# A two-layer adapter kernel on one core: rounded parts for batch 0's last mix columns, a re-laid head, and batch 1's step reordered

**Profile.** The page is one execution under the profiler, slowest core; times in us unless marked ns, Lnnn a source line. Parts: engine busy times, 40 slices in busy tenths (PEclk is TensorE's granted clock), DMA queues, the critical chain, the costliest instruction groups (busy, mean ns, idle before and its releaser), DMA issues.

```text
span 95.0 us, 1702 instructions
## 1 busy us (share of the span) xinstructions
PE 89.1 (94%) x570; PEld 80.1 (84%) x570; DVE 64.0 (67%) x176; ACT 41.4 (44%) x83; POOL 6.4 (7%) x14
## 2 busy tenths in 40 slices
PE   5999999999999999999579999999999999999970
PEld 5998999957866958998479889989988998999960
DVE  0014039699996999979396989678678774358460
ACT  0063235888399738010950780574178013231200
POOL 7400000000007800000000000000000000000000
PEclk9999999999999999999999999999999999999999
DMA  2999999999993989789813910200020020020006
GB/s 42 360 337 320 392 382 417 422 412 417 411 426 119 266 257 386 228 343 336 321 59 103 400 55 0 87 23 0 0 110 7 0 110 0 0 110 3 0 9 212
DMA packets 5854, 18.72 MB, mean 197 GB/s; under 512 B 660, under 2 KB 1940, under 8 KB 4822
## 3 DMA queue, kind: packets, MB, share of 16 engines
q1 hardware_dynamic: 4260, 16.46, 47.1%
q10 hardware_dynamic: 1586, 2.16, 6.3%
HBM read 16.26 MB, written 2.10 MB: 193 GB/s over the span
## 4 chain that ended last, share of the span: by engine, by line
PE 80%; DMA 6%; DVE 5%; SPq 2%; issue 2%; ACT 1%; ACTq 0%; DVEq 0%
PE bank L744 8%; PE bank L894 8%; PE bank L896 8%; PE bank L895 7%; DMA xT<-xT_dram 6%; PE bank L838 5%; PE bank L831 5%; PE bank L901 5%; PE bank L818 4%; PE bank L888 3%; PE bank L841 2%; PE bank L834 2%; PE bank L793 2%; PE bank L873 2%; PE bank L794 2%; PE bank L875 2%
## 5 line engine op out<-in xcount | busy, mean ns | idle before, releaser
L590 DVE TENSOR_TENSOR cond1l<-cond1f,cond1h 128x1024 fp32r<-128x1024 f32 x12 | 14.5, 1223 | 3.3 <-ACT cond1h L349 3.3
L894 PE MATMUL bank<-mix1h,yTh 128*128 128x256 f32 (+1 forms) x52 | 16.2, 312 | 0.0
L896 PE MATMUL bank<-mix1h,yTl 128*128 128x256 f32 (+1 forms) x52 | 16.1, 309 | 0.0
L895 PE MATMUL bank<-mix1l,yTh 128*128 128x256 f32 (+1 forms) x52 | 16.0, 308 | 0.0
L349 ACT CAST cond1h<-cond1f 128x1024 fp32r<-128x1024 f32 x12 | 12.6, 1049 | 0.0
L400 ACT ACTIVATE ex<-lg,top 128x8 f32<-128x8 f32 x8 | 2.4, 303 | 19.4 <-DVE top L526 19.4
L895 PEld LDWEIGHTS bank<-mix1l,yTh 128*128 128x128 f32 x52 | 9.8, 189 | 0.0
L894 PEld LDWEIGHTS bank<-mix1h,yTh 128*128 128x128 f32 x52 | 9.8, 189 | 0.0
L896 PEld LDWEIGHTS bank<-mix1h,yTl 128*128 128x128 f32 x52 | 9.8, 188 | 0.0
L744 PE MATMUL bank<-left,xT 128*128 128x84 f32 x64 | 8.0, 276 | 0.2 <-DMA xT<-xT_dram 0.2
L744 PEld LDWEIGHTS bank<-left,xT 128*128 128x128 f32 x64 | 7.5, 191 | 0.5 <-DMA xT<-xT_dram 0.3
(11 more groups left out here) (109 smaller groups left out, 185.8 us busy)
## 6 DMA issues: line engine op xcount, KB each, us to landing
cond1f<-cond_dram SPq DMA_DIRECT2D x8, 1024.0 KB, 7.2
xT<-xT_dram SPq DMA_DIRECT2D x4, 512.0 KB, 5.9
xn<-xn_dram SPq DMA_DIRECT2D x4, 512.0 KB, 7.6
out_dram<-out_sb ACTq DMA_DIRECT2D x7, 256.0 KB, 2.0
mix1f<-mix_dram SPq DMA_DIRECT2D x1, 784.0 KB, 9.8
head<-head_dram SPq DMA_DIRECT2D x1, 512.0 KB, 4.2
mix1f<-mix_dram SPq DMA_DIRECT2D x1, 512.0 KB, 10.6
head<-head_dram SPq DMA_DIRECT2D x1, 392.0 KB, 3.4
```

Source lines behind the costliest of these rows:

```text
L590: TT(cond1l[p][:, ks], cond1f[b % 3][:, ks], cond1h[p][:, ks].bitcast(fp32), ALU.subtract).then_inc(cond1_lo, 1)
L894: mm(ps, yTh[b % 2][:, k], h[:, k], start=k == 0, stop=False, skip_group_check=True)
L895: mm(ps, yTh[b % 2][:, k], l[:, k], start=False, stop=False, skip_group_check=True)
L896: return mm(ps, yTl[b % 2][:, k], h[:, k], start=False, stop=k == K - 1, skip_group_check=True)
```

**Timings so far.**

| what | value |
| --- | --- |
| median of 3 runs | 97.2 us (97.18 to 97.37) |
| profiled execution: time, span | 96.77 us, 95.0 us |
| TensorE (PE) busy | 89.1 us, 94% of the span |
| VectorE (DVE) busy | 64.0 us, 67% |
| ScalarE (ACT) busy | 41.4 us, 44% |
| transfers | 18.72 MB, mean 197 GB/s |
| granted TensorE clock | 1.00 |

**Reference program.**

```python
def layer0(x):                    # LoRA linear, then a routed low-rank product
    y = x @ W.T + b + 2.0 * (x @ A[adapter]) @ B[adapter]
    gates = softmax over the top 2 of (y @ Wr.T)          # 4 experts
    return x + 4.0 * sum_e gates[e] * (y @ A0[e].T) @ B0[e].T
def layer1(x):                    # weight by batch, then base product and low-rank delta
    y = x @ V[adapter].T
    route = normalised top 2 of softmax(y @ Wg.T)         # 8 experts
    return x + y @ Wbase.T + bbase + sum_e route[e] * (y @ A1[e].T) @ B1[e].T
```

**Modification.** Batch 0's mix part 1 was plain fp32 on `yTf`; it now runs as three passes on rounded parts `yTh[0]`, `yTl[0]`, with a copy on ScalarE and a subtraction on VectorE for them. TensorE's warming products read a built-in zero constant in place of a tile that VectorE cleared. `head` is laid out chunk by chunk, so the first transfer has 580 columns in place of 784, the second 1160 for 1024 and the third 800 for 732. The first pair of `x` comes in two transfers, one a batch, and `q0` of batches 0 and 1 runs batch by batch. The ones in `h0` are set by ScalarE, between its adapter loads, in place of GpSimd. In step b = 1, `finish(0)` goes ahead of `route1(1)`; in step b = 2, the copies of hw1T go ahead of the condition weights' split, on both engines.

```diff
@@ -47,26 +47,26 @@
 
         xT = sb("xT", [P, NB, K, T])
         xn = sb("xn", [T, NB, D])
-        C_BASE = K * Q0
-        C_BIAS = C_BASE + K * D
+
+        C_BIAS = K * (Q0 + D)
         C_ID = C_BIAS + K
         C_TIE0 = C_ID + P
         C_TIE1 = C_TIE0 + E0 * E0
         C_MINE = C_TIE1 + E1 * E1
         C_END = C_MINE + NB
         head = sb("head", [P, C_END])
-        probe0 = head[:, 0:C_BASE].rearrange("p (k q) -> p k q", k=K)
+        chunks = head[:, 0:C_BIAS].rearrange("p (k n) -> p k n", k=K)
+        probe0 = chunks[:, :, 0:Q0]
         bias0 = head[:, C_BIAS:C_ID]
         ident = head[:, C_ID:C_TIE0]
         tie0 = head[:, C_TIE0:C_TIE1]
         tie1 = head[:, C_TIE1:C_MINE]
         mine = head[:, C_MINE:C_END]
-        base0 = head[:, C_BASE:C_BASE + K * D].rearrange("p (k d) -> p k d", k=K)
+        base0 = chunks[:, :, Q0:Q0 + D]
         slots = sb("slots", [1, 2 * NB], i32)
 
         lora = sb("lora", [P, NB, 2 * K * R])
-        warm = sb("warm", [P, D])
-        yTf = warm[:].rearrange("p (k t) -> p k t", k=K)
+        yTf = sb("yTf", [P, K, T])
 
         BROW = (2 * R, 0)
         ROWS = (2 * R + 1, NB * R)
...
@@ -137,8 +137,9 @@
 
         slots_in = sem("slots_in")
         lora_in = [sem(f"lora_in{b}") for b in range(NB)]
-        HEAD = [(0, C_BASE + D), (C_BASE + D, C_BASE + 3 * D), (C_BASE + 3 * D, C_END)]
+        HEAD = [(0, Q0 + D), (Q0 + D, 3 * (Q0 + D)), (3 * (Q0 + D), C_END)]
         head_in = [sem(f"head_in{c}") for c in range(len(HEAD))]
+        x0_in = [sem(f"x0_in{b}") for b in range(2)]
         x_in = [sem(f"x_in{j}") for j in range(NP)]
         xn_in = [sem(f"xn_in{j}") for j in range(NP)]
         up0_in = sem("up0_in")
...
@@ -242,7 +246,8 @@
 
             sp.wait_ge(slots_in, 16)
             load_lora(sp, 1)
-            load_x(0)
+            for b in range(2):
+                sp.dma_start(xT[:, b:b + 1], xT_dram[:, b:b + 1]).then_inc(x0_in[b], 16)
             load_x(1)
             load_lora(sp, 4)
             load_lora(sp, 5)
...
@@ -280,11 +285,8 @@
 
             nc.gpsimd.memset(loraB[:, :, LB[1] + 1:LB[1] + 2 * R], 0.0).then_inc(loraB_pad, 1)
             for u in range(2):
-                nc.gpsimd.memset(h0[u][:], 0.0).then_inc(pads_set, 1)
-            pool.wait_ge(pads_set, 2)
-            for u in range(2):
-                nc.gpsimd.memset(h0[u][:, BROW[u] // R, 0:1], 1.0).then_inc(pads_set, 1)
-            pool.wait_ge(pads_set, 4)
+                nc.gpsimd.memset(h0[u][:], 0.0).then_inc(ones_pad, 1)
+            pool.wait_ge(ones_pad, 2)
             nc.gpsimd.memset(biasf[U0:2 * U0], 0.0).then_inc(pads_set, 1)
             nc.gpsimd.memset(up0l[U0:2 * U0].bitcast(fp32), 0.0).then_inc(pads_set, 1)
             nc.gpsimd.memset(hw0Tb[U0:2 * U0].bitcast(fp32), 1.0).then_inc(pads_set, 1)
...
@@ -301,7 +303,11 @@
             copy = nc.scalar.copy
             act.dma_start(slots[:], slots_dram).then_inc(slots_in, 16)
             act.wait_ge(slots_in, 16)
-            for b in (0, 2, 3):
+            load_lora(act, 0)
+            act.wait_ge(ones_pad, 2)
+            for u in range(2):
+                copy(h0[u][:, BROW[u] // R, 0:1], nc.const_aps.tensor(1.0, (T, 1), fp32)).then_inc(ones_set, 1)
+            for b in (2, 3):
                 load_lora(act, b)
 
             def left_fold(c):
...
@@ -314,7 +320,7 @@
             def h0_copy(u):
                 b0, b1 = UNIT[u]
                 act.wait_ge(x0_done, u + 1)
-                act.wait_ge(pads_set, 4)
+                act.wait_ge(ones_set, 2)
                 for p in range(2):
                     copy(h0[u][:, b0 + p:b1:2], q0_ps[u][:, :, p * (R + 2 * Q0):p * (R + 2 * Q0) + R]
                          ).then_inc(h0_ready, 1)
...
@@ -392,7 +398,7 @@
 
             def yT_copy(b):
                 act.wait_ge(yT_done, b + 1)
-                copy(yTf, yT_ps[:].rearrange("p (k t) -> p k t", k=K)).then_inc(yTf_ready, 1)
+                copy(yTf[:], yT_ps[:].rearrange("p (k t) -> p k t", k=K)).then_inc(yTf_ready, 1)
 
             def exp1(b):
                 act.wait_ge(route1_step, ROUTE1 * b + 1)
...
@@ -434,6 +440,7 @@
             mix_hi(slice(K // 2 * CA, K * CA))
             hw0T_copy(1)
             hw0T_copy(2)
+            copy(yTh[0][:], yT_ps[:].rearrange("p (k t) -> p k t", k=K)).then_inc(yT0_hi, 1)
             y_copy(1)
             half_high(2)
             act.wait_ge(up1_in, 16)
...
@@ -444,8 +451,12 @@
             for b in range(1, NB - 2):
                 if b + 2 in ROUND:
                     x_hi(b + 2)
+                if b == 2:
+                    hwT_hi(b - 1)
+                if b + 2 in ROUND:
                     cond_hi(b + 2, 0)
-                hwT_hi(b - 1)
+                if b != 2:
+                    hwT_hi(b - 1)
                 yT_hi_copy(b)
                 if b + 2 in ROUND:
                     cond_hi(b + 2, 1)
...
@@ -473,7 +484,6 @@
         @block.vector
         def _(dve):
             TT = nc.vector.tensor_tensor
-            nc.vector.memset(warm[:, 0:P], 0.0).then_inc(warm_zero, 1)
             dve.wait_ge(head_in[2], 16)
             nc.vector.tensor_copy(loraB[:, :, BROW[0]:BROW[0] + 2], bias0.rearrange("p (k a) -> p k a", a=1)
                                   .to_broadcast([P, K, 2])).then_inc(loraB_ready[0], 1)
...
@@ -680,6 +690,9 @@
             TT(mix1l[:, tail], mix1f[:, tail], mix1h[:, tail].bitcast(fp32), ALU.subtract).then_inc(mix1_lo[1], 1)
             hw0T_low(1)
             hw0T_low(2)
+            dve.wait_ge(yT0_hi, 1)
+            TT(yTl[0][:], yT_ps[:].rearrange("p (k t) -> p k t", k=K), yTh[0][:].bitcast(fp32), ALU.subtract
+               ).then_inc(yT0_lo, 1)
             x1_pair(1)
             route1(0)
             half_low(2)
...
@@ -687,9 +700,12 @@
             TT(up1l[:], up1f[:], up1h[:].bitcast(fp32), ALU.subtract).then_inc(up1_lo, 1)
 
             for b in range(1, NB - 2):
+                if b == 2:
+                    hwT_lo(b - 1)
                 if b > 1 and b + 2 in ROUND:
                     cond_lo(b + 2, 0)
-                hwT_lo(b - 1)
+                if b != 2:
+                    hwT_lo(b - 1)
                 yT_low(b)
                 if b == 1:
                     x1_pair(2)
...
@@ -698,10 +714,11 @@
                 if b + 2 in ROUND:
                     cond_lo(b + 2, 1)
                     if b == 1:
+                        finish(b - 1)
                         route1(b)
                     x_lo(b + 2)
-                finish(b - 1)
                 if b > 1:
+                    finish(b - 1)
                     route1(b)
                 if b < 3:
                     x1_half(3, b - 1)
...
@@ -721,14 +738,14 @@
         def _(pe):
             mm = nc.tensor.matmul
 
-            pe.wait_ge(warm_zero, 1)
+            zeros = nc.const_aps.tensor(0.0, (P, P), fp32)
             for _ in range(WARM):
-                mm(bank[5][:, 0:P], warm[:, 0:P], warm[:, 0:P], start=True, stop=True)
+                mm(bank[5][:, 0:P], zeros, zeros, start=True, stop=True)
 
             def fold_chunk(kf):
                 pe.wait_ge(head_in[(0, 1, 1, 2)[kf]], 16)
                 for kc in range(K):
-                    last = mm(fold_ps[kc // 2][:, kc % 2], base0[:, kf, kc * P:(kc + 1) * P], head[:, kf * Q0:kf * Q0 + P],
+                    last = mm(fold_ps[kc // 2][:, kc % 2], base0[:, kf, kc * P:(kc + 1) * P], chunks[:, kf, 0:P],
                               start=kf == 0 and kc % 2 == 0, stop=kf == K - 1, skip_group_check=True)
                     if kf == K - 1 and kc % 2:
                         last.then_inc(fold_done, 1)
...
@@ -737,7 +754,7 @@
                 u = 0 if b < 2 else 1
                 at = slice(0, R + Q0) if b % 2 == 0 else slice(R, R + Q0 + R)
                 to = slice(0, R + Q0) if b % 2 == 0 else slice(R + Q0, W0)
-                pe.wait_ge(x_in[b // 2], 16)
+                pe.wait_ge(x0_in[b] if b < 2 else x_in[b // 2], 16)
                 pe.wait_ge(leftA_ready[b], 1)
                 for k in ks:
                     pe.wait_ge((left_rest if u else left_first)[k // 2], 1)
...
@@ -882,6 +899,7 @@
                 pe.wait_ge(y_ready, b + 1)
                 if b == 1:
                     pe.wait_ge(yTf_ready, 1)
+                    pe.wait_ge(yT0_lo, 1)
                 if b >= 2:
                     pe.wait_ge(yT_lo, b - 1)
                 for k in range(K):
...
@@ -922,10 +940,8 @@
             for kf in range(K):
                 fold_chunk(kf)
             lora_product(0)
-            for half in (range(0, 2), range(2, 4)):
-                for b in range(2):
-                    last = q0_batch(b, half)
-            last.then_inc(x0_done, 1)
+            q0_batch(0)
+            q0_batch(1).then_inc(x0_done, 1)
             q0_batch(2, range(0, 2))
             h0_transpose(0)
             q0_batch(2, range(2, 4))
...
@@ -957,7 +973,15 @@
                 delta0_half(1, c)
             pe.wait_ge(hw0T_lo, 3)
```

(23 more changed lines are left out.)

**Forecast.** The prediction took TensorE, busy 94% of the span, to set the time. It summed 97.2 - 1.4 - 0.1 + 0.3 = 96.0 us, shaded to 95.9 for the earlier start, range 95.1 to 97.1 us.

**After the run.** Faster: a run takes 1.5% less time than it did.

| what | before | after |
| --- | --- | --- |
| median | 97.2 us (97.18 to 97.37) | 95.72 us (95.61 to 96.13), ratio 0.9852 [0.9819, 0.9884] |
| profiled execution: time, span | 96.77 us, 95.0 us | 95.61 us, 93.7 us |
| TensorE busy | 89.1 us, 94% | 89.7 us, 96% |
| TensorE's longest idle stretch after its start | 1.67 us | 0.2 us |

The change makes the kernel 1.5 us faster.

The account below looks back on a forecast made before the run.

Parts of the forecast that it names:

- The stall goes: At batch 1's low-rank product: TensorE's 1.67 us wait for the low part of hw1T vanishes, a gain of about 1.4 us.
- The reserve: 0.3 us kept back, as a judgement, from the gain at batch 1's low-rank product, because routing starts behind two additions.
- The two reorders: Finishing batch 0 before batch 1's routing and putting hw1T copies ahead of the splits: together about 1.4 us gained.
- The rounded mix part: Batch 0's last 256 columns: twelve split passes at 1.43 us replace a plain product at 1.54 us, 0.1 us less.
- The head loses 0.3 us: At the head: the table load between ScalarE's adapter loads sends those of batches 2 and 3 out later, 0.3 us lost.
- the slower case of the prediction: Adapters land some 1.7 us later, TensorE stands still, the new order leaves a small wait: about 97.6 us; chance slower 0.12.

**Why the prediction came out right, and which of its steps did not.**

The main cause: ScalarE's list held the store of batch 0, the store waited for additions that VectorE did after batch 1's routing, and all that stood behind the store came 3.00 us late, until TensorE waited 1.67 us for the low part of hw1T, an input of batch 1's low-rank product. Moving the two additions ahead of the routing frees the list. With that edit alone the store was issued at 41.95 us, where it had been 44.61 us, and the kernel took 95.53 us beside 97.44 us, ratio 0.9811 [0.9756, 0.9867], and no wait of TensorE was left in that step; with everything else and without the reorder it took 97.19 us beside 97.3 us, ratio 0.9979 [0.9954, 1.0004]. The whole change, 95.72 us beside 97.2 us, is not shown to be better than the additions alone.

Step by step:

- The stall goes: right, and somewhat undersized. The forecast was 1.67 us less 0.3 us kept back because routing would start behind the additions, a gain of about 1.4 us. The two passes about the stall are now 0.12 us apart, where they were 1.94 us apart, a gain of 1.82 us. Routing does start later, at 42.28 us for 41.32 us, of which 0.68 us is the lag that the kernel already had and 0.28 us the additions. But nothing was paid for it: its result is done at 44.26 us, and TensorE comes to it at 44.61 us. The reserve was the mis-sized term.
- The two reorders, credited with the gain together: too coarse. The additions alone take away the whole stall. The hw1T copies ahead of the condition weights' split, alone, gave 96.6 us (ratio 0.9916 [0.9887, 0.9945]): the same blocked list then held up the low part of yT, and TensorE waited 1.02 us for that. Once the list is free the copies' new place saves nothing more that the rows show: in the changed kernel ScalarE waits 1.08 us for TensorE at the copy of hw1T, and the low part of yT is done 0.22 us before TensorE takes it, where with the additions alone it was done 0.93 us before.
- The rounded mix part, 0.1 us less: right in sign, and too small. To the start of the next group it takes 1.43 us where it took 1.54 us, as forecast; but the next group itself then takes 0.94 us where it took 1.14 us behind the plain part, and to the product behind that group it is 2.37 us where it was 2.68 us, 0.31 us less.
- The head loses 0.3 us because adapters of batches 2 and 3 are issued later: this step failed. The table load, 1.28 us long, stands between ScalarE's first adapter transfer and the others, but it hardly delayed them: they were issued at 4.07 and 5.12 us, where it had been 3.98 and 5.05 us. The second went out while the load ran from 3.30 to 4.58 us, and the copy for batch 3's adapter started at 11.20 us, where it had been 11.19 us. The Trainium skill's page "Perfetto Trace Analysis", section "DVE / Act Engine Instruction", says that the sequencer is ready for the next instruction once it has pushed one into the engine's wait queue; by that, an issue behind an engine instruction need not wait for its end, and the trace agrees: 4.07 us lies ahead of 4.58 us. So the slower case of the prediction, 97.6 us through adapters that land some 1.7 us later, did not come about.
- What the sum left out: in the profiled execution 0.98 us was lost by the start of the rounded mix part, 0.68 us with that part's saving counted in. ScalarE waited 1.46 us for batch 0's condition weights and 0.41 us for batch 1's, which landed at 21.63 us, and with it waited VectorE, the routing of layer 0 and TensorE. The split of the first x pair adds an issue ahead of these loads and moves them back by 0.49 us (from 11.88 to 12.37 us). But seven traces, one a kernel, show that this is not the whole of it. The start of ScalarE's work on each batch's weights, with its wait for the transfer:

| kernel | loads issued from | batch 0's, wait | batch 1's, wait |
| --- | --- | --- | --- |
| before | 11.88 | 17.62, none | 20.44, none |
| before, additions first | 11.88 | 17.61, none | 20.43, none |
| before, copies first | 11.88 | 18.76, 0.94 | 21.26, 0.43 |
| changed, x pair whole | 11.89 | 17.81, none | 21.67, 0.94 |
| changed | 12.37 | 19.17, 1.46 | 21.65, 0.41 |
| changed, old head layout | 12.38 | 18.29, 0.79 | 22.31, 1.95 |
| changed, no reorder | 12.37 | 19.71, 2.04 | 22.20, 0.43 |

The first three have the same loads in the same order at the same times, and still one of them waits; it was 0.59 us behind the kernel before by batch 1's routing (41.91 for 41.32 us). The three that issue late all wait. So the later issue may bring the wait about more often, but the landing itself differs by a microsecond between executions, and with one trace a kernel the share of the split pair stays open. With the pair whole the kernel took 95.53 us (ratio 0.9791 [0.974, 0.9841]), which the interval of the whole change, 0.9852 [0.9819, 0.9884], overlaps. The share of the new head layout stays open as well: with the old one the kernel took 95.53 us at the median, 94.89 and 94.78 us in two of four executions, ratio 0.9774 [0.9689, 0.9859], though its traced execution, at 96.89 us, has the longest wait for batch 1's weights.

The forecast of 95.9 us thus came near 95.72 us with its main cause right, and in part by luck: in the profiled execution the two gains were 0.4 and 0.2 us larger than forecast and the loss 0.7 us larger, by another mechanism, and these errors nearly cancel.

**What to carry to other kernels.**

A transfer that waits for data, put into the list of an engine that also computes, holds back everything behind it: look for idle time ended by the store's own source, and bring that source forward. Taking one waiting item out from behind the block moved much of the wait to the next item here, as the 1.02 us show. Run each part of a change alone: here two additions moved ahead had the whole measured gain. A row that puts several issues together has to be taken apart before a delay is read into it, as the adapter issues show. A loss below a microsecond at a load that has no slack is not to be read from one trace of each kernel: here equal lists issued their first condition loads within 0.01 us of each other, and the landings differed by a microsecond.

**What the runs showed of the hardware that was not expected.**

- ScalarE issued a transfer at 4.07 us in the midst of a table load (3.30 to 4.58 us). The load ahead of them moved the two transfers behind it by 0.09 and 0.07 us, and with the other changes in the head TensorE came to the transpose of the first adapter products at 11.64 us beside 11.63 us.
- With equal loads issued at the same 11.88 us, ScalarE could start on batch 0's condition weights at 17.61 us in one execution and had to wait until 18.76 us in another.
- The two issues of the mix weights on SyncE took 0.90 or 0.91 us in the four kernels with the first x pair whole, and 1.33, 1.88 and 2.62 us in the three with the pair split (the old head layout, the change, the change without the reorder); the next condition load was issued at 15.53 to 15.56 us in the four and at 16.46 to 17.92 us in the three. What held the issues is not shown by any run.
